# Ten context buffers, ternary weights quantized in an earlier stage, and statistics in four chunks

**Trace summary.** How to read it: one execution, slowest core, us unless ns; L and a number is a source line. 1 busy time by engine, 2 the same in 40 slices (tenths; PEclk the granted TensorE clock), 3 DMA queues, 4 the chain that set the end, 5 groups by cost and what they waited for, 6 DMA issues and landing times. The chain is left out here.

```text
span 2739.9 us, 48536 instructions
## 1 busy us (share of the span) xinstructions
PE 2027.1 (74%) x16978; PEld 1516.2 (55%) x17010; DVE 1698.5 (62%) x3610; ACT 955.9 (35%) x2479; POOL 1171.9 (43%) x1481
## 2 busy tenths in 40 slices
PE   6776945644978167777777569859999999648995
PEld 5565835413856156666666346644656565336774
DVE  5543479415464978888888544547788887443335
ACT  3332211111433233334333222224666666422331
POOL 3331000354233745555555222335778787254331
PEclk8776975566989589999999789987999999869998
DMA  4225000353046200000000000014444443222336
GB/s 134 69 69 177 31 16 1 120 136 118 5 130 107 83 1 0 0 0 0 0 0 0 32 1 1 1 25 110 110 97 103 101 110 69 72 74 83 105 109 213
DMA packets 147087, 179.13 MB, mean 65 GB/s; under 512 B 30940, under 2 KB 128396, under 8 KB 142284
## 3 DMA queue, kind: packets, MB, share of 16 engines
q1 hardware_dynamic: 137084, 154.71, 21.3%
q0 software_dynamic: 9808, 21.93, 2.7%
HBM read 117.20 MB, written 58.79 MB: 64 GB/s over the span
## 5 line engine op out<-in xcount | busy, mean ns | idle before, releaser
L2525 DVE TENSOR_REDUCE mx<-bank 128x2 f32<-128x512 f32 x512 | 320.9, 679 | 98.6 <-PE bank L2387 98.4
L2491 ACT ACTIVATE e<-bank 128x512 f32<-128x512 f32 x512 | 269.7, 605 | 142.9 <-PE bank L2407 142.8
L2319 POOL TENSOR_TENSOR es<-e 128x256 f32<-128x256 f32 x384 | 271.4, 729 | 98.7 <-ACT e L2491 98.0
L2387 PE MATMUL bank<-k,q 72*128 72x256 bf16 x1024 | 205.1, 285 | 36.9 <-DMA k<-k_parts 36.7
L1680 POOL TENSOR_TENSOR q_l<-q_l,rot_l 64x1024 f32<-64x1024 f32 x64 | 150.7, 2355 | 182.1 <-DVE rot_l L1824 182.1
L2407 PE MATMUL bank<-q,k 74*128 74x256 bf16 x1024 | 197.2, 276 | 5.9 <-DMA q<-rows 3.5
L1721 PE MATMUL bank<-wvo,rd_l 128*128 128x256 f32 x512 | 120.7, 389 | 37.2 <-ACT rd_l L1779 37.2
L2387 PEld LDWEIGHTS bank<-k,q 72*128 72x128 bf16 x1024 | 92.7, 100 | 99.0 <-issue 51.0
L2424 PE MATMUL bank<-e,val 128*32 128x256 f32 x2048 | 142.9, 398 | 3.1 <-ACT nd L2486 0.7
L1699 PE MATMUL bank<-qcT,wq_abs 96*128 96x128 f32 x1024 | 125.2, 281 | 11.2 <-ACT qcT L1749 11.2
L2894 PE MATMUL bank<-w,hT 88*128 (+1 forms) x412 | 113.3, 399 | 24.6 <-ACT hT L2919 24.5
(11 more groups left out here) (452 smaller groups left out, 5272.5 us busy)
## 6 DMA issues: line engine op xcount, KB each, us to landing
q<-q_parts SPq DMA_DIRECT2D x32, 576.0 KB
k<-k_parts SPq DMA_DIRECT2D x96, 192.0 KB
got<-rows SPq DMA_DIRECT2D x71, 128.5 KB, 2.1
rows<-no_row SPq DMA_DIRECT2D x1, 9088.0 KB, 42.5
moe_rows<-zero_b SPq DMA_DIRECT2D x16, 512.0 KB, 5.8
w<-in_e0w SPq DMA_DIRECT2D x16, 512.0 KB, 3.9
moe_in<-moe_rows SPq DMA_DIRECT2D x16, 512.0 KB, 8.8
parts_y<-y SPq DMA_DIRECT2D x32, 256.0 KB, 4.6
```

The lines of the kernel that those rows point to most:

```text
L2319: nc.gpsimd.tensor_tensor(es[:, n, :], e[:, n, 0, :], e[:, n, 1, :], ALU.add).then_inc(s["sum_ready"], 1)
L2387: last = nc.tensor.matmul(scores(r)[:, qt * D:(qt + 1) * D], q[0:R, b, h * D + qt * P:h * D + qt * P + P], k[0:R, b, h * D:(h + 1) * D], s ...
L2491: nc.scalar.activation(e[:, slot(i, r), :, :].rearrange("p k n -> p (k n)"), scoresT(r)[:, :], ACT.Exp).then_inc(s["exp_ready"], 1)
L2525: v.tensor_reduce(mx[:, a.n, 0, at:at + 2], scores(r)[:, :].rearrange("p (a n) -> p a n", a=2), AX.X, ALU.max, negate=True).then_inc(s["ma ...
```

**Old kernel.**

| what | value |
|---|---|
| median of three executions | 2753.65 us |
| the profiled execution's own time / its span | 2742.11 us / 2739.9 us |
| TensorE busy / VectorE busy | 2027.1 us (74%) / 1698.5 us (62%) |
| mean granted TensorE clock | 0.867 of full speed |

**Task.**

```python
x = x + L0_xattn(layernorm(x), ctx, mask)      # softmax(x_n ctx^T / 16, masked) ctx
...
x = x + L1_xattn(layernorm(x), ctx, ctx, ...)  # its scores are summed over the batch
x = x + L1_ffn(layernorm(x), ...)
x = x + L2_xattn(layernorm(x), ctx, ...)
# L2_ffn, on layernorm(x):
def quantize(w):
    gamma = mean(abs(w))
    return clip(round(w / (gamma + 1e-8)), -1, 1)
x1 = x @ quantize(w1).T;  x2 = x @ quantize(w2).T
x = x + (sigmoid(x1) * x2) @ quantize(w3).T
```

**Change tried.** The first stage has ten context buffers. Its statistics are finished in chunks of eight tiles, each when the chunk's first tile is normalized. The ternary matrices are loaded and quantized during the scores stage of layer 1, and the quantized ones stay in SBUF through layer 1's feed-forward and layer 2's attention; their layout is one matrix after the other, with no padding. To make room, four small tiles of the think stage move into the space of the raw weights.

```diff
-        CTX, LEAD, KR, R, CH = 6, 3, 4, 3, 4
+        CTX, LEAD, KR, R, CH = 10, 3, 4, 3, 4
...
             def norm(t):
-                if t == 0:
-                    chunk_stats(0)
-                    newton_rstd(nc, c, ch.link, c.bn, c.mean, c.rstd, slice(0, PER), LN_EPS)
-                if t == PER:
-                    for n in range(1, CH):
-                        chunk_stats(n)
-                    newton_rstd(nc, c, ch.link, c.bn, c.mean, c.rstd, slice(PER, NT), LN_EPS)
+                if t % PER == 0:
+                    chunk_stats(t // PER)
+                    newton_rstd(nc, c, ch.link, c.bn, c.mean, c.rstd, slice(t, t + PER), LN_EPS)
...
 def stage_l1_scores(nc, c):
...
+        MEASURED = 2
...
         @block.sync
         def _(sp):
             sp.dma_start(wg[:, :, :], c.d["wg"].rearrange("(k p) n -> p k n", p=P)).then_inc(s["c_weights"], 16)
+            for n, name in enumerate(("t1", "t2")):
+                sp.dma_start(raw12[:, n, :].rearrange("p (k n) -> p k n", k=DK),
+                             c.d[name].rearrange("(k p) n -> p k n", p=P)).then_inc(s["q_loaded"], 16)
+            full = HID2 // P
+            sp.dma_start(raw3[:, 0:full, :], c.d["t3"][0:full * P, :].rearrange("(k p) n -> p k n", p=P)).then_inc(s["q_loaded"], 16)
+            sp.wait_ge(s["q_zero"], 1)
+            sp.dma_start(raw3[0:HID2 - full * P, full, :], c.d["t3"][full * P:HID2, :]).then_inc(s["q_loaded"], 16)
+            sp.wait_ge(s["q_loaded"], 64)
...
+                if i == MEASURED + 1:
+                    pe.wait_ge(s["q_zero"], 2)
+                    pe.wait_ge(s["q_sums"], 3)
+                    nc.tensor.matmul(magnitude, ones[:, :], abs_sums[:, :], start=True, stop=True).then_inc(s["q_total"], 1)
...
+            def magnitudes():
+                dve.wait_ge(s["q_loaded"], 64)
+                for n in range(2):
+                    v.tensor_reduce(abs_sums[:, n:n + 1], raw12[:, n, :], AX.X, ALU.add,
+                                    apply_absolute_value=True).then_inc(s["q_sums"], 1)
+                v.tensor_reduce(abs_sums[:, 2:3], raw3[:, :, :], AX.XY, ALU.add,
+                                apply_absolute_value=True).then_inc(s["q_sums"], 1)
...
+            def quantize(n):
...
+                qch.link(v.tensor_scalar(low, src, inv[:, n:n + 1], -0.5, ALU.mult, ALU.is_lt))
+                qch.link(v.tensor_scalar(src, src, inv[:, n:n + 1], 0.5, ALU.mult, ALU.is_gt))
+                qch.link(v.tensor_tensor(dst, src, low, ALU.subtract))
...
             for i in range(0, NT // WIDE):
                 for j, t in token_loop(i, WIDE):
                     dve.wait_ge(s["feat_ready"], freed(t))
                     normalize(nc, c, xn[:, j, :], t).then_inc(s["xn_ready"], 1)
+                if i == MEASURED:
+                    magnitudes()
+                if i == MEASURED + 2:
+                    scales()
+                if i >= MEASURED + 2 and i - MEASURED - 2 < 3:
+                    quantize(i - MEASURED - 2)
...
 def stage_l2_ternary(nc, c):
...
-        w12 = sb("w12", [P, DK, 2, HW], BF16); w3 = sb("w3q", [P, FT2, D], BF16)
+        w12, w3 = c.w12, c.w3
...
-        with ExitStack() as pre:
...
-                dve.wait_ge(s["q_loaded"], 64)
...
-                for n in range(3):
...
-                    ch.link(v.tensor_scalar(t3, src, inv[:, n:n + 1], -0.5, ALU.mult, ALU.is_lt))
-                    ch.link(v.tensor_scalar(src, src, inv[:, n:n + 1], 0.5, ALU.mult, ALU.is_gt))
-                    ch.link(v.tensor_tensor(dst, src, t3, ALU.subtract))
...
-                            last = nc.tensor.matmul(dst, lhsT, w12[:, k, n, hidden], start=(k == 0 and part == 0),
+                            last = nc.tensor.matmul(dst, lhsT, w12[:, n, HID2 * k + hidden.start:HID2 * k + hidden.stop], start=(k == 0 and part == 0),
...
 def layers(nc, c):
 
+    with ExitStack() as tern:
+        c.w12 = tern.enter_context(nc.sbuf_tensor("w12", [P, 2, DK * HID2], BF16))
+        c.w3 = tern.enter_context(nc.sbuf_tensor("w3q", [P, FT2, D], BF16))
+        first_layers(nc, c)
+        finish_stats(nc, c, "st5")
+        stage_l2_ternary(nc, c)
+    last_layer(nc, c)
```

More of the change, by code:

```diff
@@ L39 @@
 HID2, EPS2 = 704, 1e-8
+FT2 = -(-HID2 // P)
 H3 = 8
@@ L1034, in stage_l1_scores @@
         s = open_sems(nc, ctx, "c_weights c_zero xn_ready feat_ready feat_copied gate_ready gate_copied used_ready "
-                      "sum_done c_chain padded_ready mixT_ready")
+                      "sum_done c_chain padded_ready mixT_ready q_loaded q_zero q_sums q_total q_chain")
+        raw12 = sb("raw12", [P, 2, DK * HID2]); raw3 = sb("raw3", [P, FT2, D]); ones = sb("ones_q", [P, P])
+        below = sb("below_q", [P, FT2 * D]); abs_sums = sb("abs_sums", [P, 3]); inv = sb("inv_q", [P, 3])
         block = ctx.enter_context(nc.Block())
+        magnitude = c.bank[4][:, 0:3]
         total = c.bank[7][0:S, 0:H1 * S]
+        MEASURED = 2
         def feat(j): return c.bank[j][:, 0:D]
@@ L1050, in _ @@
             nc.gpsimd.memset(zeros[:, :], 0.0).then_inc(s["c_zero"], 1)
+            nc.gpsimd.memset(raw3[:, FT2 - 1, :], 0.0).then_inc(s["q_zero"], 1)
+            nc.gpsimd.memset(ones[:, :], 1.0).then_inc(s["q_zero"], 1)
             nc.gpsimd.memset(padded[:, :, :], 0.0).then_inc(s["c_zero"], 1)
@@ L1101, in _, with scales @@
         def _(dve):
+            v = nc.vector
+            qch = Chain(dve, s["q_chain"])
+            def magnitudes():
[5 more added lines that the diff above has]
+                                apply_absolute_value=True).then_inc(s["q_sums"], 1)
+            def scales():
+                dve.wait_ge(s["q_total"], 1)
+                qch.link(v.tensor_scalar(inv[:, :], magnitude, 1.0 / (HID2 * D), EPS2, ALU.mult, ALU.add))
+                qch.link(v.reciprocal(inv[:, :], inv[:, :]))
+            def quantize(n):
+                src = raw12[:, n, :] if n < 2 else raw3[:, :, :].rearrange("p a b -> p (a b)")
+                dst = c.w12[:, n, :] if n < 2 else c.w3[:, :, :].rearrange("p a b -> p (a b)")
+                low = below[:, 0:DK * HID2 if n < 2 else FT2 * D]
+                qch.link(v.tensor_scalar(low, src, inv[:, n:n + 1], -0.5, ALU.mult, ALU.is_lt))
+                qch.link(v.tensor_scalar(src, src, inv[:, n:n + 1], 0.5, ALU.mult, ALU.is_gt))
+                qch.link(v.tensor_tensor(dst, src, low, ALU.subtract))
             for i in range(0, NT // WIDE):
@@ L1273, in stage_l1_think @@
         row = {n: first.take(M, 1, D)[:, 0, :] for n in ("in_gamma", "in_beta", "agg_b", "pn_gamma", "pn_beta", "d2_b", "bc_b")}
+        last_x, n1, th = (first.take(M, 1, D)[:, 0, :] for _ in range(3))
+        nT = first.take(P, 1, DK * M)[:, 0, :]; hT = first.take(P, FT, M)
         then = Carve(c.raw)
@@ L1278, in stage_l1_think @@
         d1b = sb("d1_b", [P, FT])
-        last_x = sb("last_x", [M, D]); n1 = sb("n1", [M, D]); th = sb("thought", [M, D])
         bn = sb("bn_t", [M, 6]); mv = sb("mv_t", [M, 2]); ve = sb("ve_t", [M, 1]); rs = sb("rs_t", [M, 1])
-        nT = sb("nT", [P, DK * M]); hT = sb("hT_t", [P, FT, M])
         no_row = sb("no_row", [P, D]); no_home = sb("no_home", [P, T3])
@@ L1867, in _ @@
             back(NT - 1, 1)
-FT2 = -(-HID2 // P)
 def stage_l2_ternary(nc, c):
@@ L1882, in stage_l2_ternary @@
         hrest = sb("hrest_t", [P, LANES, HW]); hlow = sb("hlow_t", [P, LANES, HW], BF16)
-        s = open_sems(nc, ctx, "q_loaded q_zero q_sums q_total q_chain pad_set xn_ready feat_ready feat_copied rest_ready "
+        s = open_sems(nc, ctx, "pad_set xn_ready feat_ready feat_copied rest_ready "
                       "low_ready up_ready sig_ready h_ready turned_ready hT_ready hrest_ready hlow_ready down_ready "
                       "x_done add_chain")
-        with ExitStack() as pre:
[L1887 to L1917, removed]
-                dve.wait_ge(s["q_loaded"], 64)
[L1919 to L1926, removed]
-                for n in range(3):
[L1929 to L1932, removed]
-                    ch.link(v.tensor_scalar(t3, src, inv[:, n:n + 1], -0.5, ALU.mult, ALU.is_lt))
-                    ch.link(v.tensor_scalar(src, src, inv[:, n:n + 1], 0.5, ALU.mult, ALU.is_gt))
-                    ch.link(v.tensor_tensor(dst, src, t3, ALU.subtract))
@@ L2997, in layers, with first_layers @@
 def layers(nc, c):
+    with ExitStack() as tern:
[5 more added lines that the diff above has]
+    last_layer(nc, c)
+def first_layers(nc, c):
     with ExitStack() as keys:
@@ L3036, in layers, with last_layer @@
             stage_l2_attention(nc, c)
-    finish_stats(nc, c, "st5")
-    stage_l2_ternary(nc, c)
+def last_layer(nc, c):
     recycle(nc)
```

**Outcome.** Run time went down by 2.4%.

The changed kernel took 2690.14 us (median of four, 2686.70 to 2694.99), against 2753.81 us for the kernel before (median of four, 2750.94 to 2767.86). The ratio is 0.976, with a 95% interval of 0.9722 to 0.9798. The prediction was 2682 us, between 2655 and 2708.

The account below looks back on a forecast made before the run. The prediction took TensorE to lead the first stage but starve on context tiles. Terms: 50 - 7 + 27 = 70 us, giving 2684 us; it named 2682 us, 8 in 10 between 2655 and 2708.

Parts of the forecast that it names:

- The ternary preparation: Ternary stage, end of statistics to first normalization: of 28.4 us about 0.7 us stay; net gain 27 us.
- sums and quantizations each fit into an idle stretch of VectorE: Scores stage: VectorE idles 6.30 us per iteration; sums of about 5 us and quantizations of about 4 us fit separate iterations.
- The microsecond charged for the gate weights: Scores stage: 2.2 MB of loads come behind the gate weights and may delay them by a microsecond.
- The first stage: Ten context buffers remove TensorE's 41 us of tile waits, part of its matmuls clock higher: gain 41 to 60 us before statistics.
- if the clock does not rise, about 60 us: Case for the whole kernel: TensorE's granted clock stays as it was, and the total gain is about 60 us.
- if it rises throughout, about 90: Case for the whole kernel: TensorE's granted clock rises throughout, and the total gain is about 90 us.
- The limit of the new step: First stage: the loop scores, softmax, turn, read-out limits a step to some 4.5 to 5 us, from 7.25 us.
- The statistics: First stage: three blocks instead of one, charged 4 to 5 us each, about 7 us net loss.
- The sum: Whole kernel: 50 us first stage, less 7 us statistics, plus 27 us ternary, gives 70 us, 2684 us.
- The strongest way to slower: Steps stay 7.25 us, blocks cost 11 us more, scores stage delayed 26 against 28 saved: about 2763 us; slower 0.02.

**Why the prediction was right, and where it was not.**

The main cause of the 63.7 us: the first stage got 41.2 us shorter with ten context buffers, mostly because TensorE's matmuls then ran at a higher granted clock, and the ternary stage 27.4 us with its weights quantized earlier. With six buffers put back the first stage took 234.0 us, as long as before, and the whole 2724.17 us; with the quantization put back the ternary stage took 272.0 us, as before, and the whole 2712.36 us; everything else moved by less than the runs differ.

- **The ternary preparation, forecast 27 us, measured 27.4 us.** It was read off as the stretch from the end of the statistics to the first normalization, 28.4 us, less what any stage needs there. Now 0.6 us remain. That TensorE would not feel the work in the scores stage was right too: scores and mix took 134.6 us against 135.6. The forecast that sums and quantizations each fit into an idle stretch of VectorE was right for the sums. The first quantization had to wait 6.25 us, because the total of the magnitudes is behind a whole group of TensorE's matmuls, and it pushed the next normalization back to 651.73 us. This cost nothing, as the normalized tiles are a group ahead. The microsecond charged for the gate weights, with 2.2 MB of loads behind them, was not seen: TensorE's second group began 16.9 us into the stage, where it had begun after 18.1 us.
- **The first stage, forecast 41 to 60 us before the statistics, about 53 us by an estimate.** (41.2 us net, and about 12 us for the statistics, below.) The size was right, the reason was not, so the size is in part luck. The prediction took the 41.1 us of waits for context tiles as the gain that was sure, and the clock as an extra. The waits for tiles went, but 32.9 us of waits for the softmax loop came, and TensorE's idle time fell only from 52.3 to 44.5 us. What fell was busy time, 134.7 to 101.5 us for the same 800 matmuls (35 to 222 us before, 35 to 181 us after), with the granted clock at 0.89 of full speed instead of 0.74. With TensorE's waits in the kernel before filled by useless matmuls, and six buffers as before, the granted clock was 0.94, and 1.00 from 95 to 150 us; the stage took 203.7 us, 31.1 us less. With ten buffers, no filler and the statistics in the same one block it took 189.7 us, 45.0 us less. So about 70% of what the buffers gave came through the clock, and the stops cost more that way than by their length. The branch "if the clock does not rise, about 60 us" counted all 41 us of waits as saved; idle time fell by 8 us, and what the buffers give at the old clock no run shows. The branch "if it rises throughout, about 90" needs 70 us from this stage, more than the 41 to 60 us stated for it; between the statistics blocks the clock was 1.00, and the softmax loop still held a step at 4.43 us or more.
- **The limit of the new step, forecast 4.5 to 5 us, measured 4.43 to 4.63 us,** set by the loop that was named: scores, softmax, turn, read-out. The step before was misread: it was called 7.25 us for nearly all tiles from one pair of read-outs; from the read-out at 77.63 us to that at 215.32 us there are 21 steps of 6.56 us on average.
- **The statistics, forecast 7 us net, measured about 12 us.** This is the term that was sized wrong. Each block was priced at 4 to 5 us, from 2.71 us of sums and about 3 us of chain. In the loop a block takes 7.1 us, against 6.0 us ahead of the loop in the kernel before; some of its small instructions stretch while GpSimd works (below), and the read-outs around the first are 10.37 us apart (55.31 to 65.68 us) instead of about 4.54: 5.8 us each, 17.5 us for three. The one block of before had cost 5.5 us (12.07 us instead of 6.56). With the statistics in one block again and ten buffers, the read-outs around that block are 14.96 us apart instead of about 4.6: it costs 10.4 us where it had cost 5.5. So 4.9 of the 12 us are not the chunking: the same block costs more in the faster pipeline, which leaves less slack to hide it. By the stops the chunking costs the other 7.1 us, by the end of the stage 3.9 us (193.6 against 189.7 us). With six buffers three blocks cost no more than one, 234.0 against 234.7 us.
- **The sum** was 70 us, which gives 2684 us; the forecast named 2682 us without a reason for the other 2, and 2690 us were measured, 63.7 us less than before. The two stages give 68.6 us: about 3 us more than the 50 us put on the first stage and about 5 us more for the statistics nearly cancel, which is luck. The rest is within what the runs differ. Single runs of the kernel before lie between 2742.11 and 2767.86 us, and the last stage alone took 388.6 us in one profile and 404.9 to 408.6 us in five others, one of them without anything of the change.
- **The strongest way to slower,** that the softmax loop would keep the step at 7.25 us, had the right loop and the wrong length: it allows 4.5 us.

The Trainium skill, "Perfetto Trace Analysis", section "Optimization Strategy", says that the same gap repeating on the engine that should be saturated can mean too little room to allocate the next tile, the buffer count among the causes. The trace agrees: 24 waits of 1.7 us on average with six buffers, none with ten. The Trainium skill, "TensorE: Matmul & The Clock Gate", section "HAM oscillation — how this bites in real kernels", tells of a loop whose wait for the next slice lets the clock fall again at every tile. The trace agrees in kind, 0.74 with such waits in every step and 0.89 and 0.94 where they were gone or filled.

**What to carry to other kernels.**

A short stop of TensorE in every step can cost more through the granted clock than by its length, so before pricing the removal of a wait, compare the duration of the same matmul inside and outside the stretch (here 1.06 and 0.70 us) and read the clock row. Filling the wait with matmuls that do nothing is a cheap way to measure that share by itself. Preparation that depends on no data of its stage is worth its whole length when an earlier stage has an engine idle and its consumers run a group ahead.

**What the runs showed of the hardware.**

The granted clock was a surprise: TensorE was busy for 72% of the stretch before (134.7 of 187.0 us) and 70% after (101.5 of 146.0 us), yet the clock was 0.74 and 0.89. And the 0.89 is not the clock of an ordinary step: between two statistics blocks it was 1.00. The busy rows before, and after between the second block and the third:

```profile
78.00:215.00 137.00, 101.16 (x608) 82.37 (x607) 62.05 (x213) 50.92 (x211) 49.34 (x103) 0.74 0.27 72
```

```profile
112.00:137.00 25.00, 18.98 (x166) 15.53 (x166) 15.92 (x56) 12.40 (x56) 13.53 (x29) 1.00 0.37 100
```

The busy share is 74% and 76%. What differs is the stops: in the first stretch 1.7 us on average and up to 2.5 us in each step of 6.6 us, in the second 1.0 us on average and at most 1.3 us in each step of 4.5 us. With ten buffers and the statistics in one block, stops of at most 1.6 us left the clock at 1.00 from 72 to 170 us. Whether the length of a stop or the rhythm of the steps decides, no run separates. Behind the statistics blocks it is otherwise: after the three stops of 5.1 to 5.2 us the matmuls fell to the lower level (0.69 us for a pair that takes 0.44 us elsewhere) and came back within a step or two.

Small VectorE instructions on 8 columns take 0.17 us alone, but up to 0.58 us while GpSimd works. From the timeline after, inside a statistics block:

```profile
57.18 0.61 POOL L337 TENSOR_TENSOR k_rest<-ctx_in 128x256 f32<-128x256 f32 x1
57.28 0.54 DVE L194 TENSOR_SCALAR mean_all<-mean_all 128x8 f32<-128x8 f32 x1
...
58.21 0.61 POOL L340 TENSOR_TENSOR k_parts_a<-k_rest 128x256 bf16<-128x256 f32 x1
58.30 0.55 DVE L198 TENSOR_SCALAR small<-small 128x8 f32<-128x8 f32 x1
58.88 0.17 DVE L199 TENSOR_SCALAR small<-small 128x8 int32<-128x8 int32 x1
```

Both long ones end with the GpSimd instruction that began just before them. The Trainium skill, "SBUF — State Buffer", section "Who interferes with whom", says that VectorE and GpSimd share a pair of ports, and that a VectorE instruction in a two-port mode contends for it: whichever issues first holds the pair for its whole instruction and blocks the other. The 0.54 and 0.55 us agree with it; which mode these instructions ran in, the trace does not show. The chain of 18 instructions took 4.4 us here (56.70 to 61.07 us), against 3.2 us ahead of the loop in the kernel before (17.35 to 20.59 us).
